# A ViT layer with routed experts on one core: two raw images in SBUF, layer norms split between ScalarE and VectorE, expert rows that carry their gate shares

### What is the reference?

```python
tok = concatenate([main, xl, xr, yu, yd]);  h = layernorm(tok) * ln_g + ln_b
h = concatenate([cls_tok, h])                      # 197 tokens of 128
h = h + attention(layernorm(h))                    # 8 heads, softmax, projection + bias
x = layernorm(h)
p, e = top_k(softmax(x @ router_w.T + bias), 6);  p = p / (sum(p) + 1e-9)
y = sum over the 6 experts of p * (silu(x Wg) * (x Wu)) Wd, dropped where an expert is over capacity
out = h + shared(x) / 2 + y
```

### What does the change do?

- The raw image has two buffers instead of one, in partitions 0 to 47 and 64 to 111; the loads of pairs 0 and 1 are both issued at the start, and the packs are spread over the steps as `PACKS` says.
- The reciprocal root of the variance is `exp(-0.5 * ln(var + eps))` on ScalarE; GpSimd's four small operations a norm go. The three normalisations move from ScalarE to VectorE.
- A row in `x_slots` is 192 floats instead of 128: the token's features and its 64 shares. In the middle phase VectorE multiplies the expert's output by the share as it leaves PSUM, with a column index read from a table by `value_load`; the 24 `match` operations a pair that picked the shares in the first phase go. Loads, scatters and the zero fill move rows of 768 B. The combination in the last phase is one plain addition instead of four multiply-adds.
- `XROOM` is 8 instead of 6, and a load waits for `ye_read` instead of `xg_t`.

```diff
+PACKS = ((0, 1), (2,), (3,), (4,), (), (5,), (6,), (7,))
+ROW = 128 + 64
-XROOM = 6
+XROOM = 8
...
-        image = pixels[0:48].rearrange("p (t x) -> p t x", x=GRID * PS)
+        image = [pixels[64 * q:64 * q + 48].rearrange("p (t x) -> p t x", x=GRID * PS) for q in range(2)]
...
-        xg = part(TILE, XROOM)
+        xg = part(2 * ROW, XROOM)
...
 # SyncE
-            load_image(0)
+            load_image(0, 0)
+            load_image(1, 1)
...
-            sp.wait_ge(pack_done, At(sp, 0).nth(0, 7, 8))
-            load_image(1)
...
+                if at.on(0) and (not at.fixed or at.i + 2 < PAIRS):
+                    sp.wait_ge(pack_done, at.nth(0, 7, 8))
+                    load_image(at.pair(-2), at.par(0))
...
-                        sp.wait_ge(xg_t, n - XROOM + 1)
+                        sp.wait_ge(ye_read, n - XROOM + 1)
...
 # ScalarE
+            def root(n, value):
+                act.wait_ge(var_ready[n], value)
+                go(var_ln[:, n, :], mv[:, n, :, 1], ACT.Ln, bias=eps_sb[:, 0:1]).then_inc(ln_ready[n], 1)
+                act.wait_ge(ln_ready[n], value)
+                go(rstd[:, n, :], var_ln[:, n, :], ACT.Exp, scale=-0.5).then_inc(rstd_ready[n], 1)
...
-            def normalise(n, dst, src):
-                for j in range(4):
-                    last = go(dst[:, j, :], src[:, j, :], ACT.Identity, bias=shift[:, n, j:j + 1],
-                              scale=rstd[:, n, j:j + 1])
-                return last
...
+                    if on(-1):
+                        if s == 0:
+                            act.wait_ge(image_in[at.par(-1)], at.images(-1))
+                            act.wait_ge(conv_done, v[1])
+                        for n in PACKS[s]:
+                            pack(at, n // 2, n % 2).then_inc(pack_done, 1)
+                    if s == 0 and on(4):
+                        act.wait_ge(xn2_ready, v[5])
+                        root(2, v[4])
+                    if s == 2 and on(1):
+                        act.wait_ge(xn1_ready, v[2])
+                        root(1, v[1])
+                    if s == 7 and on(0):
+                        act.wait_ge(h0_shifted, v[1])
+                        root(0, v[0])
...
+            nc.scalar.preload_act_table_set("natural_log_exp_and_others")
...
 # VectorE
+            def normalised(n, dst, src):
+                for j in range(4):
+                    last = V.tensor_scalar(dst[:, j, :], src[:, j, :], mv[:, n, j, 0:1], rstd[:, n, j:j + 1],
+                                           ALU.subtract, ALU.mult)
+                return last
...
+                            for j in range(4):
+                                last = V.scalar_tensor_tensor(h0[:, j, :], bank[0:T, 1, 128 * j:128 * j + 128], mv[:, 0, j, 0:1],
+                                                              lng_sb[:], ALU.subtract, ALU.mult)
...
-                            V.tensor_tensor(z[:], z[:], lng_sb[:].unsqueeze(1).to_broadcast([T, 4, 128]), ALU.mult
-                                            ).then_inc(z_scaled, 1)
+                            for j in range(4):
+                                last = V.scalar_tensor_tensor(h0[:, j, :], h0[:, j, :], rstd[:, 0, j:j + 1], lnb_sb[:],
+                                                              ALU.mult, ALU.add)
...
-                            V.tensor_tensor(h0[:], z[:], lnb_sb[:].unsqueeze(1).to_broadcast([T, 4, 128]), ALU.add
-                                            ).then_inc(h0_shifted, 1)
...
-                        for c in range(TOPK):
-                            last = V.scalar_tensor_tensor(match[:, c, :], key_e[:, j, :], six[:, j, c:c + 1],
-                                                          share_tok[:, j, 0:EXPERTS], ALU.is_equal, ALU.mult,
-                                                          accum_out=gains[:, j, c:c + 1])
-                        last.then_inc(matched, 1)
...
-                    V.tensor_copy(y_e[:, t % 3, :], bank[:, 6 + t % 2, 0:TILE]).then_inc(ye_read, 1)
+                    expert = dve.value_load(expert_of[0:1, t:t + 1], min_val=0, max_val=EXPERTS - 1)
+                    for h in range(2):
+                        last = V.tensor_scalar(y_e[:, t % 3, 128 * h:128 * h + 128], bank[:, 6 + t % 2, 128 * h:128 * h + 128],
+                                               xg[:, t % XROOM, bass.ds(expert + (ROW * h + 128), 1)], None, ALU.mult)
+                    last.then_inc(ye_read, 1)
...
 # GpSimd
-                G.tensor_scalar(neg_mean[:, n, :], mv[:, n, :, 0], -1.0, None, ALU.mult)
-                G.tensor_scalar(var_eps[:, n, :], mv[:, n, :, 1], EPS, None, ALU.add).then_inc(eps_added[n], 1)
-                pool.wait_ge(eps_added[n], value)
-                G.tensor_tensor(rstd[:, n, :], var_eps[:, n, :], half_neg[:], ALU.pow).then_inc(rstd_ready[n], 1)
-                pool.wait_ge(rstd_ready[n], value)
-                G.tensor_tensor(shift[:, n, :], neg_mean[:, n, :], rstd[:, n, :], ALU.mult).then_inc(shift_ready[n], 1)
...
-                                         xn2[at.ring(k)][0:w, j, :], None,
+                                         rows[at.ring(k)][0:w, j, :], None,
```

More of the change, by code:

```diff
@@ L144, in vit_layer @@
         h1 = [sb(f"h1{q}", [T, 4, 128]) for q in range(2)]
-        xn2 = [sb(f"xn2{q}", [T, 4, 128]) for q in range(RING)]
+        rows = [sb(f"rows{q}", [T, 4, ROW]) for q in range(RING)]
+        xn2 = [t[:, :, 0:128] for t in rows]
+        share_tok = [t[:, :, 128:ROW] for t in rows]
         xT2 = [sb(f"xT2{q}", [128, COLS]) for q in range(2)]
-        before_f = xn2[0][:].rearrange("p j d -> p (j d)")[:, 0:2 * T].rearrange("p (a b) -> p a b", a=2)
+        before_f = rows[0][:].rearrange("p j d -> p (j d)")[:, 0:2 * T].rearrange("p (a b) -> p a b", a=2)
         logit = sb("logit", [T, 4, EXPERTS])
@@ L158, in vit_layer @@
         slot = sb("slot", [T, 4, EXPERTS])
-        share_tok = sb("share_tok", [T, 4, 128])
         counts = sb("counts", [T, EXPERTS])
-        key = sb("key", [T, 4 * EXPERTS + 4 * 8])
-        key_e = key[:, 0:4 * EXPERTS].rearrange("p (j e) -> p j e", j=4)
-        gains = key[:, 4 * EXPERTS:].rearrange("p (j k) -> p j k", j=4)
+        key = sb("key", [T, 4 * EXPERTS])
+        key_e = key[:].rearrange("p (j e) -> p j e", j=4)
         first_slot = sb("first_slot", [T, EXPERTS])
@@ L205, in late @@
             return dead[0][0:rows, dead[1] - width:dead[1]]
-        keys = late(T, 4 * (4 * EXPERTS + 32)).rearrange("p (c n) -> p c n", c=4)
+        keys = late(T, 4 * 4 * EXPERTS).rearrange("p (c n) -> p c n", c=4)
         silu_b = q_sb[0][:, 0, 0:PAIR]
@@ L237, in vit_layer @@
         pair_of = outT[:].rearrange("p a n -> p (a n)")[0:1, 0:TILES].bitcast(I32)
+        expert_of = late(1, TILES).bitcast(I32)
         wanted = heads[:, 0:TILES]
@@ L273, in vit_layer @@
         var_ready = [per_pair(f"var_ready{n}") for n in range(3)]
-        eps_added = [per_pair(f"eps_added{n}") for n in range(3)]
+        ln_ready = [per_pair(f"ln_ready{n}") for n in range(3)]
         rstd_ready = [per_pair(f"rstd_ready{n}") for n in range(3)]
-        shift_ready = [per_pair(f"shift_ready{n}") for n in range(3)]
         z_ready = per_pair("z_ready")
-        z_scaled = per_pair("z_scaled")
         h0_shifted = per_pair("h0_shifted")
@@ L377, in vit_layer @@
         h1_keep = nc.dram_tensor("h1_keep", [PAIRS, T, 4 * 128], F32, kind="Internal").ap()
-        key_keep = nc.dram_tensor("key_keep", [SPARSE, T, 4 * EXPERTS + 32], F32, kind="Internal").ap()
-        x_slots = nc.dram_tensor("x_slots", [EXPERTS * STRIDE, 128], F32, kind="Internal").ap()
-        y_slots = nc.dram_tensor("y_slots", [TILES * TILE, 128], F32, kind="Internal").ap()
+        key_keep = nc.dram_tensor("key_keep", [SPARSE, T, 4 * EXPERTS], F32, kind="Internal").ap()
+        x_slots = nc.dram_tensor("x_slots", [EXPERTS * STRIDE, ROW], F32, kind="Internal").ap()
+        y_slots = nc.dram_tensor("y_slots", [TILES * TILE + 1, 128], F32, kind="Internal").ap()
         x_view = x.rearrange("(p b) c (t y) x -> p c y b t x", b=2, y=PS)
-        pixel_view = image.rearrange("p t (x q) -> p q t x", q=PS)
+        pixel_view = [image[q].rearrange("p t (x q) -> p q t x", q=PS) for q in range(2)]
         out_view = out.rearrange("(p b) t d -> p t b d", b=2)
@@ L414, in images @@
             def images(self, k):
-                m = (self.i - k + 1) * IMAGE
-                return m if self.fixed else self.eng.snap(self.loop * (UNROLL * IMAGE) + m)
+                m = ((self.i - k) // 2 + 1) * IMAGE
+                return m if self.fixed else self.eng.snap(self.loop * (UNROLL // 2 * IMAGE) + m)
             def pair(self, k):
@@ L474, in _, with load_image @@
         def _(sp):
-            def load_image(p):
+            def load_image(p, q):
                 for n in range(6):
                     c, b = n // 2, n % 2
-                    sp.dma_start(image[16 * c:16 * c + 16, GRID * b:GRID * (b + 1), :], x_view[p, c, :, b, :, :]
```

(51 more changed lines are left out.)

99 lines of the change are left out of this document (30 added, 69 removed).

### What did one profiled run look like?

How to read it: one execution, slowest core, us unless ns; L and a number is a source line. 1 busy time by engine, 2 the same in 40 slices (tenths; PEclk the granted TensorE clock), 3 DMA queues, 4 the chain that set the end, 5 groups by cost and what they waited for, 6 DMA issues and landing times. The chain is left out here.

```text
span 2842.9 us, 52999 instructions
## 1 busy us (share of the span) xinstructions
PE 2443.7 (86%) x14435; PEld 1609.6 (57%) x14435; DVE 1731.3 (61%) x5659; ACT 1395.9 (49%) x2443; POOL 1304.7 (46%) x1606
## 2 busy tenths in 40 slices
PE   2788888888888888888950999999999999999999
PEld 1454555555555555555640888888555555555555
DVE  3356776766767676565750444444577777777764
ACT  4676676766767677676620444444222222222222
POOL 0015666666666664110110222222477777777710
PEclk8688777777777777887865999999999999999999
DMA  7224434344343442322003444444555565556542
GB/s 158 32 28 73 73 65 75 62 74 75 62 76 62 73 75 48 49 37 38 19 30 115 142 153 152 152 153 153 165 156 156 151 162 151 161 156 156 147 122 77
DMA packets 265844, 288.82 MB, mean 102 GB/s; under 512 B 49809, under 2 KB 246662, under 8 KB 265176
## 3 DMA queue, kind: packets, MB, share of 16 engines
q1 hardware_dynamic: 227160, 237.34, 35.6%
q0 software_dynamic: 38400, 48.19, 6.9%
HBM read 195.63 MB, written 90.01 MB: 100 GB/s over the span
## 5 line engine op out<-in xcount | busy, mean ns | idle before, releaser
L1540 POOL DMA_INDIRECT room<-y_slots,index x480 | 552.4, 1151 | 175.2 <-issue 172.2
L1476 POOL DMA_INDIRECT x_slots<-xn,index x480 | 483.1, 1006 | 175.1 <-issue 175.1
L1083 ACT ACTIVATE room<-bank 128x394 f32<-128x394 f32 x396 | 197.6, 499 | 598.1 <-PE bank L888 578.6
L643 PE MATMUL bank<-q_sb,k_sb 32*99 32x197 f32 x2048 | 296.4, 416 | 184.6 <-ACT probT L962 184.6
L937 ACT ACTIVATE room<-room 48x784 f32<-48x784 f32 x256 | 390.4, 1525 | 19.3 <-DMA room<-in_x 16.0
L1152 DVE TENSOR_REDUCE negm<-bank 99x4 f32<-99x788 f32 x256 | 249.6, 975 | 207.8 <-PE bank L631 207.7
L1390 DVE TENSOR_TENSOR room<-room,bank 128x394 f32<-128x394 f32 x396 | 222.6, 562 | 241.8 <-PE bank L890 236.5
L888 PE MATMUL bank<-x_now,gu_sb 128*128 128x394 f32 x792 | 328.0, 496 | 3.9 <-DMA x_now<-x_keep 3.9
L962 ACT ACTIVATE probT<-bank 99x788 f32<-99x788 f32 x256 | 211.8, 827 | 238.2 <-PE bank L643 235.9
L890 PE MATMUL bank<-x_now,gu_sb 128*128 128x394 f32 x792 | 327.4, 495 | 0.0
L868 PE MATMUL bank<-room,down_sb 128*128 128x394 f32 x792 | 326.5, 494 | 0.0
(11 more groups left out here) (188 smaller groups left out, 4019.8 us busy)
## 6 DMA issues: line engine op xcount, KB each, us to landing
room<-shares SPq DMA_DIRECT2D x768, 98.5 KB
room<-in_x SPq DMA_DIRECT2D x192, 196.0 KB
room<-x_slots SPq DMA_DIRECT2D x248, 128.0 KB, 2.1
y_slots<-room SPq DMA_DIRECT2D x248, 128.0 KB, 2.0
x_slots<-room SPq DMA_DIRECT2D x64, 128.0 KB, 1.7
x_slots<-xn,index POOLq DMA_INDIRECT x480, 2.4
room<-y_slots,index POOLq DMA_INDIRECT x480
h_keep<-h SPq DMA_DIRECT2D x32, 198.0 KB
```

Source lines behind the costliest of these rows:

```text
L643: last = mm(bank[0:T, 5 + n, NTOK * kt:NTOK * kt + NTOK], k[32 * r:32 * r + 32, g, j:j + T], q[32 * r:32 * r + 32, g, NTOK * b:NTOK * b + ...
L1476: G.indirect_dma_start(x_slots, bass.IndirectOffsetOnAxis(ap=index[at.ring(k)][0:w, j, c:c + 1], axis=0), xn2[at.ring(k)][0:w, j, :], None ...
L1540: G.indirect_dma_start(yg[0:w, c % 2, n, :], None, y_slots, bass.IndirectOffsetOnAxis(ap=index_y[c][0:w, j, n % TOPK:n % TOPK + 1], axis=0 ...
```

### How fast was the old version?

| | before |
|---|---|
| median of 3 runs | 2841.47 us (2834.44 to 2841.59) |
| profiled execution, its own time | 2844.68 us |
| its span | 2842.9 us |
| PE busy | 2443.7 us (86%) |
| DVE (VectorE) busy | 1731.3 us (61%) |
| ACT (ScalarE) busy | 1395.9 us (49%) |
| POOL (GpSimd) busy | 1304.7 us (46%) |
| DMA | 288.82 MB, mean 102 GB/s |

### What was expected?

The prediction took TensorE to bound the last phase and its waits for ScalarE's exp to cost time in the first; 2841 - 55 - 10 + 5 + 15 = 2796 us, range 2725 to 2860.

### What happened to the run time?

The kernel now needs 8.6% less time.

| | before | after |
|---|---|---|
| median | 2841.53 us (4 runs, 2834.44 to 2844.55) | 2597.01 us (4 runs, 2594.89 to 2608.65) |
| ratio of after to before, 95% interval | | 0.9143 (0.9108 to 0.9178) |
| span of the profiled execution | 2842.9 us | 2606.7 us |
| first phase, to the first DMA of the zero fill | 1486.9 us | 1189.7 us |
| zero fill, to the first tile load | 72.5 us | 72.7 us |

The account below looks back on a forecast made before the run.

Parts of the forecast that it names:

- ScalarE is late with the exp: First phase: normalisations leaving ScalarE relieve 3.3 us a pair, half counted as shorter iteration, over about 35 iterations: -55 us.
- VectorE isn't the limit: First phase: VectorE loses 5.3 us of matches a pair and gains about 3 us of normalising; no term.
- The start, -10 us: Start: second image buffer removes most of the packs' 16.0 us wait, but its load precedes the constants: -10 us.
- The zero fill goes by SyncE's issue, not by its bytes, +5 us: Zero fill: SyncE's issue sets the pace, so half as many bytes again cost little: +5 us.
- The middle phase, +15 us: Middle phase: larger loads, a value_load and two VectorE operations in place of one lengthen the x_slots load loop: +15 us.
- The last phase gives nothing: Last phase: bound by TensorE, so the lighter combination on VectorE returns nothing.
- The way to a slower kernel: Zero fill +36 us, middle phase +50 us, first phase with start only -30 us: 2897 us; chance of slower 0.18.

### Why was the prediction right in its direction and wrong in its size?

The forecast was 2796 us, 45 us less than before, with a range of 2725 to 2860; the kernel took 2597 us, 244 us less (ratio 0.9143, 0.9108 to 0.9178).

**The main cause** is in the first phase, which became 297 us shorter (1189.7 instead of 1486.9 us). Before, ScalarE had 4.5 to 6.3 us of other work (normalisations, and packs, its copies of the raw image for the convolution, among it) ahead of two of the exps that TensorE waited for. TensorE stood idle for 1.1 to 3.3 us, three times a pair, and behind the two longer gaps its granted clock was 0.50, the 1.2 GHz level, for 5.2 and 8.6 us in which it was busy throughout. The change takes the normalisations off ScalarE and spreads the packs, so the exps come in time, the gaps are short, and the clock from 200 to 1000 us rises from 0.78 to 0.93. A pair takes 34.2 us instead of 44.1. TensorE's busy time a pair fell from 37.2 to 31.2 us with the same matmuls, and its idle time from 6.9 to 3.1 us: 6.0 of the 9.9 us came with the clock. Busy time times clock is 29.0 us a pair in both. That gaps cost more than they last was tested by itself: the kernel before, with its score matmuls computed six more times a pair where TensorE stood idle, 5.2 us of useless work, ran in 2782 instead of 2845 us, with the clock at 0.89.

The Trainium skill, page "TensorE: Matmul & The Clock Gate", section "HAM oscillation — how this bites in real kernels", describes a kernel whose recurring waits drop the clock again and again, so that each burst of matmuls starts slowly. This trace agrees in that: before the change, behind each of the 36 gaps of 2.2 and 3.3 us between 200 and 1000 us the granted clock of the next 5 us was 0.50 to 0.64.

**Step by step.**

- *ScalarE is late with the exp, and its relief of 3.3 us a pair shortens the pair by half of that, 1.6 us: -55 us.* The wait was the right one, and the relief was right: with only the normalisations moved to VectorE and the roots to ScalarE, ScalarE's work fell by 3.5 us a pair. The step that failed is that a pair gets back half of the relief. The pair became 6.0 us shorter, 3.1 us in TensorE's idle time, which is nearly the whole relief, and 2.9 us in its busy time, as the clock rose from 0.78 to 0.85; the kernel's time fell by 157 us, where 55 was forecast. The sum had no term for the clock, although the profile's clock strip stood mostly at 7 and 8 in the first phase and at 9 in the middle and last phases.
- *The packs* entered the sum only at the start. Their new order, with the second image, took 149 us off by itself, at the same amount of ScalarE work. This term was missing. Of the 5.1 us that a pair became shorter, 4.5 were busy time at a higher clock (0.87). Packs and normalisations together took off 247 us, less than 149 + 157. Both shorten the same waits for exps (184.6 us before, 112.3 and 90.8 with one, 37.5 with both); how much of the shortfall is that, and how much is VectorE, 92% busy with both, was not taken apart.
- *The roots taken off GpSimd* had no term, and needed none: with the roots left on GpSimd and only the normalisations moved the kernel took 2675 us (0.9408, 0.9386 to 0.9430), with both moved 2681 us (0.9446, 0.9422 to 0.9471).
- *VectorE isn't the limit, so the matches that it loses bring nothing.* This held only for pairs of 44 us, with VectorE 70% busy. With packs and normalisations changed but the rows and matches of before, VectorE was busy 92% (737 of 800 us) and TensorE's scores waited 16.9 us for its maxima over the run; with the new rows they waited 4.4 us, the pair took 34.2 us instead of 36.2, and the first phase was 43.5 us shorter. This term was missing too.
- *The start, -10 us.* Both parts of this term are there, but its -10 us can't be read off. The packs' wait for the image fell from 16.0 us to nothing that shows, and the load of the second image did stand ahead of the constants: the first convolution began at 34.2 us instead of 24.8. But no later pack waited for a load any more, and the first pair's routing came 36.5 us earlier (183.9 instead of 220.4 us), part of it by the other changes.
- *The zero fill goes by SyncE's issue, not by its bytes, +5 us.* Right, and the cost was less still, 72.7 against 72.5 us: 64 DMAs were issued in 70.3 us before and after, at 176 GB/s instead of 115.
- *The middle phase, +15 us.* The direction and the loop were right, the size was four times too small: +60 us. The loop from load to load, with larger loads, a value_load (the register load that gives the share's column, 0.31 + 0.19 us) and two operations on VectorE, became what sets the pace; TensorE fell from 95 to 89 us busy in 100. Without the value_load first to last load took 462 us instead of 488, against 430 us before, and the whole kernel 21 us less. The other 31 us were not split further: the larger loads (2.5 us to landing instead of 2.0), stores that land later (2.4 instead of 2.0) and the second VectorE operation are left for them. A load is tied to VectorE by SyncE's order, in which the store of an earlier tile stands ahead of it: SyncE waited 108.2 us for VectorE before stores in this phase, 39.5 us before the change.
- *The last phase gives nothing.* Right: 841.8 and 842.7 us.
- *The way to a slower kernel.* Its middle phase, +50 us, was nearer to the 60 us measured than the 15 us of the sum. Its two other parts did not come: the zero fill did not follow its bytes, and ScalarE waited only 23.6 us in the whole run for VectorE's variances.

So the rows with shares, taken by themselves on top of the rest, paid nothing: 2592 us without them, 2597 us with them, intervals overlapping. Packs and normalisations made the gain.

### What carries over to other kernels?

Where the granted clock of a stage is below full, price a gap of TensorE by the slow stretch behind it, not by its length: look at busy time times clock a unit of work, which stays nearly the same (28.5 to 29.2 us a pair in the seven kernels with the same matmuls) when only the clock and the waits change. The order in which a side engine takes its work can be worth as much as the amount: spreading the packs, at the same work, gave 149 us, and taking 3.5 us a pair off ScalarE gave 157. And a part of a change that helps one stage should be priced in each later stage that reads its data: here the rows gave 43.5 us in one stage and lost as much or more in the next.

### What did the runs show of the hardware that was not expected?

- A gap's length alone does not tell whether the granted clock falls. Before, a gap of 1.1 us was followed by 0.50 two microseconds later; in the kernel after, TensorE was busy 0.10 of the 2 us from 734 to 736 us and the clock stayed at 1.00 for the 12 us behind. With only roots and normalisations moved, gaps of 1.23 us were followed by 0.53 to 0.58 in the next 5 us, and gaps of 1.33 us by 1.00.
- Useless matmuls in TensorE's gaps made a kernel faster by 2.3% (ratio 0.9769, 0.9743 to 0.9795).
- The four normalising operations of a norm took 1.50 to 1.65 us on ScalarE and 1.11 to 1.25 us on VectorE. The Trainium skill, page "Trainium Architecture — The Big Picture", section "The five engines, in one table", lists simple arithmetic as what ScalarE is not for; the two durations agree in direction.
- ScalarE's log and exp for a root took 0.30 and 0.20 us, GpSimd's power 1.05 us; where the roots stood made no difference to the whole time that the runs can show (0.9446 and 0.9408, intervals overlapping).
- A register load on VectorE cost 0.31 us, and 0.19 us for the address, each on the path of every tile whose load the chain passed through.
